# Last up unit moved forward, the last quantised row in three parts, x turned in halves, and the scaling of probabilities dealt out anew

**Trace summary.** One profiled execution on the slowest core, in us unless ns is written; L12 is line 12 of the kernel. 1 busy time (PEld: TensorE's weight loads), 2 busy tenths in 40 slices (PEclk: granted clock), 3 DMA queues, 4 the chain that ended last, 5 costly groups with the idle time before them and its releaser, 6 DMA issues.

```text
span 82.4 us, 1399 instructions; the slowest of 8 cores (80.7 to 82.5 us)
## 1 busy us (share of the span) xinstructions
PE 73.3 (89%) x471; PEld 55.2 (67%) x471; DVE 41.5 (50%) x120; ACT 44.0 (53%) x97; POOL 45.6 (55%) x61
## 2 busy tenths in 40 slices
PE   4959999996979999999999979999996979999750
PEld 1154769962529999999999959986953738354430
DVE  1402002535163754733335399946969928398540
ACT  6001115571727999755556109763889898540200
POOL 3130000399999999999999971570386604232020
PEclk9999999999999999999999999999999999999996
DMA  1798999999999999999999972000000064000001
GB/s 29 117 232 255 334 271 321 328 291 327 288 342 326 308 330 344 293 317 399 346 274 322 271 310 118 11 0 8 0 0 0 3 245 168 0 0 0 8 0 64
DMA packets 5505, 15.66 MB, mean 190 GB/s; under 512 B 621, under 2 KB 1530, under 8 KB 5370
## 3 DMA queue, kind: packets, MB, share of 16 engines
q1 hardware_dynamic: 5498, 15.57, 60.2%
HBM read 15.43 MB, written 0.14 MB: 189 GB/s over the span
## 4 chain that ended last, share of the span: by engine, by line
PE 41%; DMA 28%; POOL 14%; DVE 8%; ACT 3%; issue 2%; SPq 1%; DVEq 0%
DMA down_w<-moe_down_dram 23%; POOL up_lo L439 10%; PE bank L862 6%; PE bank L982 5%; PE bank L995 5%; PE bank L895 5%; DMA arena<-wh_t_dram 5%; PE bank L960 4%; DVE arena L693 3%; ACT arena L823 2%; PE bank L1045 2%; PE bank L869 1%; PE bank L1109 1%; POOL rstd L432 1%; PE bank L1074 1%
## 5 line engine op out<-in xcount | busy, mean ns | idle before, releaser
L439 POOL TENSOR_TENSOR up_lo<-up_raw,up_hi 128x704 fp32r<-128x704 f32 (+1 forms) x18 | 29.9, 1691 | 10.8 <-ACT up_hi L731 10.8
L862 PE MATMUL bank<-zeros_b 128*128 128x512 bf16 x61 | 17.9, 422 | 1.2 <-DVE zeros_b L520 1.2
L982 PE MATMUL bank<-down_w,hid_t 128*128 128x256 f32 x50 | 13.6, 383 | 0.6 <-DMA down_w<-moe_down_dram 0.5
L731 ACT CAST up_hi<-up_raw 128x704 fp32r<-128x704 f32 (+1 forms) x18 | 13.8, 783 | 0.0
L960 PE MATMUL bank<-up_hi,xt_hi 128*128 128x352 f32 (+1 forms) x36 | 11.0, 386 | 0.5 <-ACT xt_hi L795 0.5
L806 ACT ACTIVATE sg<-bank,rstd 128x176 f32<-128x176 f32 x18 | 7.3, 412 | 7.1 <-PE bank L960 7.0
L589 DVE COPY hid_t<-bank 128x128 f32<-128x128 f32 (+1 forms) x18 | 6.1, 339 | 9.5 <-PE bank L972 9.3
L862 PEld LDWEIGHTS bank<-zeros_b 128*128 128x128 bf16 x61 | 6.5, 107 | 6.5 <-issue 1.3
L982 PEld LDWEIGHTS bank<-down_w,hid_t 128*128 128x128 f32 x50 | 8.3, 190 | 1.8 <-DVE hid_t L589 1.2
L960 PE MATMUL bank<-up_hi,xt_lo 128*128 128x352 f32 (+1 forms) x36 | 8.7, 324 | 0.0
L960 PE MATMUL bank<-up_lo,xt_hi 128*128 128x352 f32 (+1 forms) x36 | 8.7, 324 | 0.0
(11 more groups left out here) (157 smaller groups left out, 109.3 us busy)
## 6 DMA issues: line engine op xcount, KB each, us to landing
up_raw<-moe_up_dram SPq DMA_DIRECT2D x17, 352.0 KB, 13.6
down_w<-moe_down_dram SPq DMA_DIRECT2D x5, 640.0 KB, 17.7
w1n<-w_dram SPq DMA_DIRECT2D x1, 1408.0 KB, 17.3
arena<-ctx_t_dram SPq DMA_DIRECT2D x2, 512.0 KB, 6.7
sw_b<-sw_dram SPq DMA_DIRECT2D x1, 832.0 KB, 4.4
w2n<-w_dram SPq DMA_DIRECT2D x1, 704.0 KB, 19.6
up_raw<-moe_first_dram SPq DMA_DIRECT2D x1, 368.0 KB, 9.5
arena<-wg_dram SPq DMA_DIRECT2D x1, 256.0 KB, 7.5
```

The lines of the kernel that those rows point to most:

```text
L439: nc.gpsimd.tensor_tensor(up_lo[:, k % WBUFS, 0:w], up_raw[:, k % RAWS, 0:w], up_hi[:, k % WBUFS, 0:w].bitcast(F32), ALU.subtract).then_in ...
L731: nc.scalar.copy(up_hi[:, k % WBUFS, 0:w], up_raw[:, k % RAWS, 0:w]).then_inc(w_hi, 1)
L862: mm(bank[b][:], zeros_b[:, 0:P], zeros_b[:], start=True, stop=True)
L982: last = mm(ACC, hid_t[:, e % HTS, o:o + P], down_w[:, j, :], start=False, stop=j == CH - 1)
```

**Old kernel.**

- time of the kernel, median of 3 (lowest to highest): 84.84 us (83.69 to 84.96)
- the profiled execution: 84.29 us
- its span on the slowest core: 82.4 us (80.7 to 82.5 over the cores)
- busy: TensorE matmul, ScalarE, VectorE, GpSimd: 73.3, 44.0, 41.5, 45.6 us
- granted clock of TensorE, by core: 0.989 to 1.0
- chain that ended last, by engine: PE 41%, DMA 28%, POOL 14%, DVE 8%, ACT 3%, issue 2%

**Computes.**

```python
x = x + L0_xattn(layernorm(x), ctx, ctx, ...)      # retention-like attention, group norm, gate
x = x + L0_ffn(layernorm(x), ...)                  # 16 experts, top 6, and a shared one

def L1_xattn(q, k, v, gamma):                      # 8 heads of 32 rows of the sequence axis: one head a core
    qk = einsum('bhdq,bhdl->bhql', qh, kh) * scale
    return gamma * einsum('bhql,bhdl->bhdq', softmax(qk), vh)
x = x + L1_xattn(layernorm(x), ctx, ctx, gamma)

def ste(v): s = max(abs(v).max(-1) / 127, 1e-8); return clip(round(v / s), -127, 127) * s
def L1_ffn(x, w_gate_up, w_down):                  # I = 704
    gate, up = split(ste(x) @ ste(w_gate_up).T)
    return ste(silu(gate) * up) @ ste(w_down).T
x = x + L1_ffn(layernorm(x), ...)
```

**Change tried.** The last `up` is issued right behind the one before it. The scores of one batch go back to one bank and their maxima are taken in one instruction; the product that starts the accumulation of the values waits for nothing of its own and stands behind the first turned batch; of the eight scalings of probabilities GpSimd does five instead of six and VectorE three instead of two, and VectorE's copy of the first turned batch comes after its scalings. x is turned into two banks and copied by ScalarE and VectorE, one half each. The hidden row is scaled in three parts of two blocks, turned into three banks, copied by ScalarE, ScalarE and VectorE; the down products go by block, both output halves together. Fillers: one fewer beside the first turned batch, one fewer behind the turn of x, one fewer behind the turn of the hidden row.

```diff
--- before.py
+++ after.py
@@ -295,7 +295,7 @@
         half_guarded = sem("half_guarded")
         xm_ready = sem("xm_ready")
         xq_turned = sem("xq_turned")
-        xq_copied = sem("xq_copied")
+        xq_copied = [sem(f"xq_copied{c}") for c in range(KD)]
         gate4_done = sem("gate4_done")
         up4_done = sem("up4_done")
         gate4_read = sem("gate4_read")
@@ -324,13 +324,13 @@
 
         S_BANK = [bank[1], bank[2], bank[3], bank[7]]
         SCORES = [[S_BANK[b][:, q * S:(q + 1) * S] for q in range(ST)] for b in range(B)]
-        SCORES[0][1], SCORES[1][1] = bank[6][:, 0:S], bank[4][:, 0:S]
+        SCORES[0][1] = bank[6][:, 0:S]
         PT_BANK, LAST_PT = [bank[4], bank[5], bank[0]], [bank[1], bank[2]]
         PV_PS = bank[6][:, 0:D]
-        XQT_PS, HMT_PS = bank[4], [bank[5], bank[6]]
+        XQT_PS, HMT_PS = [bank[4][:, 0:P], bank[1][:, 0:P]], [bank[5], bank[6], bank[1]]
         GATE4, UP4 = [bank[1], bank[3]], [bank[2], bank[7]]
         DN_PS = [bank[0][:, 0:P], bank[4][:, 0:P]]
-        HPART = 4
+        HPARTS = 3
 
         PIECES = [(w1n, slice(r, min(r + 3, R1)), range(r, min(r + 3, R1))) for r in range(0, R1, 3)]
         PIECES += [(w2n, slice(c, c + 1), range(R1 + c, R1 + c + 1)) for c in range(KD)]
@@ -476,7 +476,7 @@
                                         ALU.mult, ALU.add).then_inc(w_scaled_pool, 1)
             for b in range(B - 1):
                 pool.wait_ge(rsum_ready, b + 1)
-                for q in range(ST):
+                for q in range(ST if b < 2 else 1):
                     nc.gpsimd.tensor_scalar(prob[:, b, q, :], prob[:, b, q, :], rsums[:, b, q:q + 1], 0.0,
                                             ALU.mult, ALU.add).then_inc(prob_ready[0], 1)
             pool.wait_ge(var_ready, NORMS)
@@ -649,23 +649,28 @@
                 dve.wait_ge(prob_turned, b + 1)
                 nc.vector.tensor_copy(prob_t[:, b, :, :].rearrange("p l q -> p (l q)"), PT_BANK[b][:]).then_inc(prob_copied[0], 1)
 
-            for b in range(2):
-                for q in range(ST):
-                    half_maximum(b, q)
+            for q in range(ST):
+                half_maximum(0, q)
+            maximum(1)
             inverse_sums(0)
             maximum(2)
             inverse_sums(1)
             maximum(3)
             dve.wait_ge(sw_turned, 1)
             nc.vector.tensor_copy(sw_rows[:], SWT_PS).then_inc(sw_copied, 1)
+
+            def scaled(b, q):
+                nc.vector.tensor_scalar(prob[:, b, q, :], prob[:, b, q, :], rsums[:, b, q:q + 1], None,
+                                        ALU.mult).then_inc(prob_ready[1], 1)
+
             inverse_sums(2)
-            probs_out(0)
-
+            dve.wait_ge(rsum_ready, 3)
+            scaled(2, 1)
             for q in range(ST):
                 dve.wait_ge(exp_done, ST * (B - 1) + q + 1)
                 link(nc.vector.reciprocal(rsums[:, B - 1, q:q + 1], sums[:, B - 1, q:q + 1]))
-                nc.vector.tensor_scalar(prob[:, B - 1, q, :], prob[:, B - 1, q, :], rsums[:, B - 1, q:q + 1], None,
-                                        ALU.mult).then_inc(prob_ready[1], 1)
+                scaled(B - 1, q)
+            probs_out(0)
             dve.wait_ge(prob_turned, B + 1)
             src, dst = last_turned(1)
             nc.vector.tensor_copy(dst, src).then_inc(prob_copied[0], 1)
@@ -684,6 +689,8 @@
 
             dve.wait_ge(rstd_ready, NORMS)
             link(nc.vector.tensor_scalar(sx[:, 1:2], sx[:, 3:4], rstd[:, 4:5], None, ALU.mult))
+            dve.wait_ge(xq_turned, KD)
+            nc.vector.tensor_scalar(xqt[:, 1, :], XQT_PS[1], -MAGIC, None, ALU.add).then_inc(xq_copied[1], 1)
 
             dve.wait_ge(sw_in, 16)
             for hf in range(2):
@@ -706,10 +713,11 @@
                                                 op0=ALU.mult, op1=ALU.max))
             link(nc.vector.reciprocal(sh[:, 4:5], sh[:, 3:4]))
 
-            for cols in (slice(0, HPART * P), slice(HPART * P, I4)):
+            for part in range(HPARTS):
+                cols = slice(part * 2 * P, min((part + 1) * 2 * P, I4))
                 nc.vector.tensor_scalar(hm[:, cols], h4[:, cols], sh[:, 4:5], MAGIC, ALU.mult, ALU.add).then_inc(hm_ready, 1)
-            dve.wait_ge(hm_turned, 2)
-            nc.vector.tensor_scalar(hqt[:, HPART:, :], HMT_PS[1][:, 0:(C4 - HPART) * P].rearrange("p (c q) -> p c q", q=P),
+            dve.wait_ge(hm_turned, HPARTS)
+            nc.vector.tensor_scalar(hqt[:, 4:6, :], HMT_PS[2][:, 0:2 * P].rearrange("p (c q) -> p c q", q=P),
                                     -MAGIC, None, ALU.add).then_inc(hq_copied[1], 1)
             for c in range(KD):
                 cols = slice(c * P, (c + 1) * P)
@@ -840,17 +848,17 @@
             for i in range(EARLY_TURNS, TURNS):
                 turned_weights(i)
             act.wait_ge(xq_turned, 1)
-            nc.scalar.activation(xqt[:], XQT_PS[:, 0:D].rearrange("p (c q) -> p c q", c=KD), ACT.Copy,
-                                 bias=-MAGIC).then_inc(xq_copied, 1)
+            nc.scalar.activation(xqt[:, 0, :], XQT_PS[0], ACT.Copy, bias=-MAGIC).then_inc(xq_copied[0], 1)
             act.wait_ge(xn4_ready, 1)
             nc.scalar.copy(xres[:], PV_PS).then_inc(x4_copied, 1)
             for hf in range(2):
                 cols = slice(hf * HALF4, (hf + 1) * HALF4)
                 act.wait_ge(gate4_read, hf + 1)
                 nc.scalar.activation(th[:, cols], gs[:, cols], ACT.Silu).then_inc(silu4_done, 1)
-            act.wait_ge(hm_turned, 1)
-            nc.scalar.activation(hqt[:, 0:HPART, :], HMT_PS[0][:, 0:HPART * P].rearrange("p (c q) -> p c q", c=HPART),
-                                 ACT.Copy, bias=-MAGIC).then_inc(hq_copied[0], 1)
+            for part in range(2):
+                act.wait_ge(hm_turned, part + 1)
+                nc.scalar.activation(hqt[:, 2 * part:2 * part + 2, :], HMT_PS[part][:, 0:2 * P].rearrange("p (c q) -> p c q", q=P),
+                                     ACT.Copy, bias=-MAGIC).then_inc(hq_copied[0], 1)
 
         @block.tensor
         def _(pe):
@@ -999,6 +1007,8 @@
 
             for s in range(UNITS - 1):
                 up(s)
+                if s == UNITS - 2:
+                    up(UNITS - 1)
                 if s == GUS - 1:
                     pe.wait_ge(x2_copied, 1)
                     mm(ACC, ident, xres[:], start=True, stop=False)
@@ -1015,7 +1025,6 @@
                         down(s - 4)
                     down(s - 3)
             turn_hidden(UNITS - 3)
-            up(UNITS - 1)
             down(UNITS - 4)
             turn_hidden(UNITS - 2)
             down(UNITS - 3)
@@ -1040,7 +1049,10 @@
 
             def turn_probs(b):
                 for q in range(ST):
-                    pe.wait_ge(prob_ready[0], b * ST + q + 1)
+                    if (b, q) == (2, 1):
+                        pe.wait_ge(prob_ready[1], 1)
+                    else:
+                        pe.wait_ge(prob_ready[0], b * ST + q + 1)
                     for l in range(ST):
                         last = nc.tensor.transpose(PT_BANK[b][:, l * S + q * P:l * S + (q + 1) * P],
                                                    prob[:, b, q, l * P:(l + 1) * P], ident)
@@ -1053,15 +1065,14 @@
             nc.tensor.transpose(SWT_PS, sw[:], ident).then_inc(sw_turned, 1)
             pe.wait_ge(x3_copied, 1)
             warm(WARM_SCORES, 0)
-            pe.wait_ge(exp_done, 2 * ST)
-            mm(PV_PS, ident, xres[:], start=True, stop=False)
             for b in range(B - 1):
                 if b == 1:
+                    mm(PV_PS, ident, xres[:], start=True, stop=False)
                     pe.wait_ge(sw_copied, 1)
                 turn_probs(b)
-                warm(b < 2, 0)
+                warm(b == 1, 0)
             for q in range(ST):
-                pe.wait_ge(prob_ready[1], q + 1)
+                pe.wait_ge(prob_ready[1], q + 2)
                 for l in range(ST):
                     last = nc.tensor.transpose(LAST_PT[q][:, l * P:(l + 1) * P], prob[:, B - 1, q, l * P:(l + 1) * P], ident)
                 last.then_inc(prob_turned, 1)
@@ -1080,11 +1091,11 @@
             warm(WARM_QUANT, 2)
             pe.wait_ge(xm_ready, 1)
             for c in range(KD):
-                last = nc.tensor.transpose(XQT_PS[:, c * P:(c + 1) * P], xm[:, c * P:(c + 1) * P], ident)
-            last.then_inc(xq_turned, 1)
-            warm(WARM_TURN, 2)
+                nc.tensor.transpose(XQT_PS[c], xm[:, c * P:(c + 1) * P], ident).then_inc(xq_turned, 1)
+            warm(1, 2)
             pe.wait_ge(wq_copied, TURNS)
-            pe.wait_ge(xq_copied, 1)
+            pe.wait_ge(xq_copied[0], 1)
+            pe.wait_ge(xq_copied[1], 1)
             for hf in range(2):
                 for dst, o, done in ((GATE4, 0, gate4_done), (UP4, I4, up4_done)):
                     for c in range(KD):
@@ -1093,21 +1104,23 @@
                     last.then_inc(done, 1)
             warm(WARM_HIDDEN, 0)
```

(26 more changed lines are left out.)

**After the run.** New time over old: 0.9923, so faster.

The changed kernel took 83.25 us (median of 10 runs, 83.05 to 83.61) beside 84.12 us for the kernel before on the same chip (median of 10, 83.69 to 84.96): a ratio of 0.9923, 95% interval 0.9898 to 0.9948, so about 0.65 us less (0.44 to 0.86). The two medians differ by 0.87 us; gains are told here by the ratio and its interval. The profiled execution took 83.51 us, its slowest core 81.6 us. Ratios are taken of the executions in which no core was held up; some executions profiled for the experiments were up to about 3% slower because of single cores, and the medians over eight cores that are read from them differ by no more than 0.01 us from those of undisturbed ones.

What follows compares the result with a forecast made beforehand. After the routed experts' weights land no engine is the bound; short steps handed from engine to engine set the end. Gains of 0.15 + 0.1 + 0.4 = 0.65 us on 84.84 give about 84.2 us, range 83.2 to 84.9.

Steps and rivals of the forecast that it cites:

- The row: Quantised hidden row: down products start near 77.6 and end near 78.85 us, a gain of about 0.4 us in all.
- a second scaling: End of the quantised row: both output halves complete together, so two 0.35 us scalings follow one another, giving back 0.35 us.
- shorter fill: Quantised row: named as what leaves about 0.4 us after 0.35 of the 0.6 us won is given back.
- The last up unit: End of the expert layer: its 0.97 us of TensorE work only changes places, TensorE busy on both sides; counted as nothing.
- The probabilities: Scaling of probabilities: last turned copy starts at about 66.35 instead of 66.50 us, a gain of 0.15 us.
- The turn of x in halves: Turn of x: two parallel half copies replace one 0.38 us ScalarE copy, a gain of 0.1 us.
- The way to a slower end: Last stage: TensorE's granted clock falls, its groups take twice as long, about 85.6 us; chance of slower 0.03.

**Why the prediction was right, and where a step of it was wrong.**

The prediction was a gain of 0.65 us, within 2%; 0.65 us was measured in one comparison (ratio 0.9923, 95% interval 0.9898 to 0.9948) and 0.77 us in another, on a second chip (0.9909 of 84.5 us). The direction and the main cause were foreseen, but that the size agrees to the hundredth is luck: the traces account for 0.50 us, one step was missed (0.24 us lost), one was set too low (0.54 us for 0.4) and one too high (0.05 us at most for 0.1). The time itself, 84.2 us, was 0.95 us too high, as it was reckoned from 84.84 us, the median of three executions, and ten gave 84.12 us. The 83.25 us measured is close to the lower end of the predicted range, 83.2.

**The main cause is the quantised hidden row, handed over in three parts of two blocks with the down products taken block by block.** From the first part of the row to the last add the kernel needs 3.47 us instead of 4.01 us, 0.54 us less, on every core: the first transpose starts 0.13 us sooner behind its smaller part, the first down product 0.55 us sooner behind the first transpose, the products take 0.16 us less, and 0.30 us is given back behind them. With only this part put into the kernel before, that stretch was 3.47 us, the medians of all other stretches stayed as before, and the kernel took 0.9870 of the time before (0.9832 to 0.9907). With only this part taken out of the change, the stretch was back at 4.01 us, and on one chip that kernel took 0.9994 (0.9949 to 1.0040) where the whole change took 0.9909 (0.9870 to 0.9947). On another chip the same kernel had come out at 0.9915 with an interval of 0.9836 to 0.9995, too wide to decide.

**The row: mechanism right, term mis-sized.** The prediction gave it 0.4 us. It had the down products starting 1.34 us after the first part of the row and ending 2.59 us after it; they started after 1.40 and ended after 2.38 us. It expected the end behind them to give back 0.35 us, all of it for a second scaling, and it gave back 0.30: 0.26 for the scaling, 0.10 because the last add took 0.39 instead of 0.29 us, less 0.06 because the scaling begins before the last product ends. Its sum does not close: 0.63 us won at the end of the products less 0.35 is 0.28, and the "shorter fill" that made it 0.4 has no number of its own. The term that was mis-sized is the down products, 1.25 us by the prediction and 0.98 us measured (1.14 before). Two things make them short. By block each pair of blocks brings four products, 0.22 us of work, and the next copy lands 0.21 us after the first product starts, so the fifth waits only 0.04 us. And the last block, of 64 rows, costs 0.15 us on the way in and 0.16 on the way out instead of 0.055: twelve products without any wait took 1.14 us by output half, which meets it twice, and 0.94 us by block. The prediction has nothing on that. With the products issued by output half again they ran dry after two, took 1.40 us, and the stretch was 3.58 us. A second filler put back behind the transposes made it 3.63 us, so up to 0.16 us of the gain hangs on the filler that was removed.

**The last up unit: "I count nothing" was wrong.** The prediction argued that 0.97 us of TensorE work only changes places, as TensorE was busy on both sides of it. It had been the cover for VectorE's copy of turned hidden columns. With the unit moved ahead, only a down product and a transpose (0.43 and 0.11 us) stand between the transpose of unit 15, the third from last, and the down product that needs its copy. That is 0.54 us, and the copy with its handovers takes 0.52 us (0.04 + 0.42 + 0.06), yet it comes too late: what needs it is the weight load, which otherwise starts with the transpose in front, 0.28 us after the transpose of unit 15 ended (54.36 less 54.08 us). It started 0.24 us after that, and the four matmuls behind it take 1.10 us instead of 0.86. The stretch from the up product of unit 16, the last but one, to the next statistics went from 6.80 to 7.04 us. With the unit put back it was 6.80 us. With the unit forward but the transposes one down product earlier it was 6.45 us, and TensorE waited for no copy at all. So the move costs 0.24 us in the order in which it was made, and in another order there is no wait left for it to lengthen.

The trace agrees with the Trainium skill, page "TensorE: Matmul & The Clock Gate", section "Step-by-step: what each phase is for": a weight load is pulled ahead of matmuls in flight, so the next tile's weights load while this tile's matmul runs. In the kernel before the load at 54.65 us runs under the transpose that started at 54.64 us. Here that overlap is lost when the weights are a copy that has not landed: the matmuls of one copy cost 0.24 us more.

**The probabilities: size right, one path not named.** Predicted 0.15 us, measured 0.15 to 0.16 us (6.31 to 6.16 us from the first maximum to the value products) in each of the kernels that has this part. The last pair is scaled 0.25 us sooner, as predicted. Taking two maxima in one instruction delays the exponentials behind it by 0.13 us, for which the prediction allowed 0.1. The postponed 0.68 us copy ends at 66.26 us, where the last transposes end at 66.21, so the last copy begins right behind both. The prediction looked at VectorE alone. Before the change TensorE was as late: its work ahead of the last transposes, with two fillers of 0.21 us in it, ended at 66.00 us, and VectorE's scaling at 65.96. The change also took one filler out there and moved the product that starts the accumulation, and no run shows how much of the 0.15 us would have come without that.

**The turn of x in halves: too high.** Predicted 0.1 us, found 0.02 us to the first gate product and 0.03 us in the stretch behind it. Half a copy takes 0.28 us on ScalarE and 0.29 us on VectorE where the whole took 0.38 us on ScalarE: most of it is not proportional to the columns. And VectorE starts 0.06 us later after the turn than ScalarE did, though both waited for both transposes. Of the 0.09 us that the shorter copy saves, 0.02 us are left.

**The way to a slower end did not happen.** Three fillers fewer left the granted clock at 0.993 to 1.000 on all cores of the changed kernel (0.989 to 1.000 before), the upper of its two levels, 2.4 GHz, and the transposes of the row took 0.85 us as before. The prediction counted two fillers. Its price of 85.6 us for this way does not come out of its rows either: 0.85 and 1.14 us taken twice make 86.2 us from 84.2, and the gate and up products (1.35 us) would come on top.

**What stays open.** The stretches explain 0.50 us; the times show 0.65 and 0.77 us, with intervals of about 0.2 and 0.3 us on either side, so that 0.50 us lies inside both. The row parts alone came out 1.1 us faster where their stretch gives 0.54 us, and the interval of its ratio (0.8 to 1.4 us) leaves that out. When the weights land differs by up to 1.8 us from core to core within one execution, and the slowest core sets the time; whether such scatter is the whole of the difference isn't shown. Nor are the medians the slowest core: in three of the profiled executions with the last up unit in its old place one core took 7.12 to 7.16 us instead of 6.80, where a transpose waited over 0.5 us for VectorE's hidden columns.

**What to carry to other kernels.**

Work that only changes places on a busy engine is free only if it covered nothing where it stood: look up which copy or handover runs under it, and whether what is left is longer than that copy with its two handovers. Count what is left only up to where the weight load that needs the copy would start, not up to its product: here 0.54 us to the product looked enough for 0.52 us, and 0.28 us to the load was not. In a chain of transpose, copy and product, cut the parts so that the products of one part last until the next copy lands, and order them by the part that arrives. Where one block is shorter than the others, see how often the order steps to it and back. Where whole times scatter by more than the effect, compare stretches between landmarks core by core, and then confirm on one chip, with the part taken out and with the part alone.

**What the runs showed of the hardware that had not been expected.**

TensorE's products of the hidden row, 128 columns each, start 0.055 us apart while the blocks have 128 rows. The step to the block of 64 rows took 0.15 us and the step back 0.16 us, on every core of every profiled execution, also where all copies had landed. Twelve products took 1.14 us with two steps there and one back, and 0.94 us with one step there.

A copy or scaling out of PSUM has a large fixed part: ScalarE took 0.28 us for 128 columns and 0.38 us for 256, VectorE 0.28 us for 128 and 0.42 us for 256. Cutting one copy of 256 columns into two on two engines therefore saved no more than 0.1 us in the copy, and 0.02 us in all.

VectorE's last add, 128 columns with both inputs in SBUF, took 0.29 us when GpSimd's add had ended before it (the kernel before, and the changed kernel with the products by output half), and 0.39 us when it began 0.22 us into GpSimd's 0.45 us add (the changed kernel and all others with products by block). It then ended 0.16 us after GpSimd's. The Trainium skill, page "SBUF — State Buffer", section "SBUF: two separate sides", says that a VectorE operation with two SBUF inputs and a GpSimd operation that reads SBUF share a pair of ports, and that whichever starts first holds it for its whole instruction. The trace fits that in direction and not in size, if a held-up instruction is taken to do nothing until the other ends: the add would then take 0.29 us behind the 0.23 us left of GpSimd's, 0.52 us in all (estimate from these rows), and it took 0.39. Either a part of it that needs no shared port runs during the wait, or it is only slowed; no run here tells the two apart. In this kernel the 0.10 us lie at the end of the chain and are part of what the order by block gives back.
